# One-hot matrices by one comparison over 128x2048, from index rows stored with the chunks' offsets taken off

**Trace summary.** One profiled execution on the slowest core, in us unless ns is written; L12 is line 12 of the kernel. 1 busy time (PEld: TensorE's weight loads), 2 busy tenths in 40 slices (PEclk: granted clock), 3 DMA queues, 4 the chain that ended last, 5 costly groups with the idle time before them and its releaser, 6 DMA issues.

```text
span 1539.1 us, 96103 instructions
## 1 busy us (share of the span) xinstructions
PE 1494.3 (97%) x42363; PEld 1322.5 (86%) x42363; DVE 1391.9 (90%) x3287; ACT 944.7 (61%) x2882; POOL 758.7 (49%) x948
## 2 busy tenths in 40 slices
PE   6899999999999998999999999999999999999996
PEld 3567776766777677999999999999999999999996
DVE  7899999999999999589889989999999999899987
ACT  6677777777777764455555555555555555555553
POOL 2566766776676775444343434333433343343432
PEclk8999999999999999999999999999999999999999
DMA  6243434344444433000000000000000000000001
GB/s 230 55 90 90 90 90 95 92 95 104 108 105 105 93 76 115 4 15 12 15 15 14 13 15 15 13 14 15 15 13 14 15 14 13 15 15 13 14 15 17
DMA packets 170019, 75.61 MB, mean 49 GB/s; under 512 B 140728, under 2 KB 155232, under 8 KB 169600
## 3 DMA queue, kind: packets, MB, share of 16 engines
q1 hardware_dynamic: 168928, 69.38, 19.7%
q10 hardware_dynamic: 672, 0.09, 0.0%
HBM read 33.71 MB, written 11.60 MB: 29 GB/s over the span
## 4 chain that ended last, share of the span: by engine, by line
PE 89%; DVE 6%; issue 2%; ACT 2%; POOL 1%; ACTq 0%; DVEq 0%; POOLq 0%
PE psB L1502 34%; PE psA L1531 15%; PE psQ L1186 13%; PE psA L1536 7%; PE psQ L1228 7%; PE psO L1276 6%; PE psA L1164 2%; PE psB L1210 2%; DVE room L810 1%; PE psO L1264 1%; PE psB L1285 1%; DVE ss L832 1%; ACT front L524 1%; DVE oT L899 1%; POOL S L437 0%
## 5 line engine op out<-in xcount | busy, mean ns | idle before, releaser
L1502 PE MATMUL psB<-first,Wx 128*128 128x64 f16 x9216 | 291.2, 193 | 1.7 <-issue 0.7
L1531 PE MATMUL psA<-ts,Cp 128*128 128x64 f16 x8160 | 280.5, 193 | 7.5 <-ACT ts L1602 7.0
L1502 PE MATMUL psB<-first,Whh 128*128 128x64 f16 x9072 | 286.1, 193 | 0.5
L1502 PEld LDWEIGHTS psB<-first,Wx 128*128 128x128 f16 x9216 | 278.3, 98 | 2.9 <-issue 2.4
L1502 PEld LDWEIGHTS psB<-first,Whh 128*128 128x128 f16 x9072 | 273.6, 98 | 0.9 <-issue 0.9
L1186 PE MATMUL psQ<-Wx,front 128*128 128x512 f16 x1152 | 270.0, 385 | 3.9 <-DVE front L988 3.9
L1602 ACT ACTIVATE ts<-qst 128x256 f16<-128x256 f32 x192 | 80.1, 417 | 312.0 <-DVE qst L1717 312.0
L1531 PEld LDWEIGHTS psA<-ts,Cp 128*128 128x128 f16 x8160 | 255.9, 98 | 9.0 <-ACT ts L1602 8.0
L1186 PEld LDWEIGHTS psQ<-Wx,front 128*128 128x128 f16 x1152 | 109.2, 99 | 124.7 <-issue 6.4
L810 DVE TENSOR_SCALAR room<-rows,lidx 128x512 f16<-128x512 f16 x256 | 182.4, 754 | 0.1
L1978 POOL TENSOR_TENSOR en<-rz,dn 128x256 f32<-128x256 f32 x64 | 46.6, 729 | 260.9 <-issue 258.3
(11 more groups left out here) (207 smaller groups left out, 3025.0 us busy)
## 6 DMA issues: line engine op xcount, KB each, us to landing
front<-in_x SPq DMA_DIRECT2D x32, 256.0 KB, 3.0
rows<-rows_dram SPq DMA_DIRECT2D x64, 128.0 KB, 2.9
out<-ot SPq DMA_DIRECT2D x508, 16.0 KB, 1.8
x<-x SPq DMA_DIRECT2D x29, 224.0 KB
Whh<-in_L_cond_W_qkv SPq DMA_DIRECT2D x12, 256.0 KB, 7.5
room<-in_L_cond_W_hh SPq DMA_DIRECT2D x12, 256.0 KB, 2.7
room<-in_L_cond_W_ih SPq DMA_DIRECT2D x12, 256.0 KB, 2.8
wih_dram<-room SPq DMA_DIRECT2D x12, 256.0 KB, 3.1
```

What stands on the lines that cost most here:

```text
L1502: last = mm(o, W_[:, i, c, g * PART:(g + 1) * PART], src[:, j, c, :], start=False, stop=False, skip_group_check=True)
L1531: mm(psF[:, s % 2, m, :], Cp[:, i, c, m * PART:(m + 1) * PART], ts_[:, 0, c, :], start=(c == 0 and m == 0 and i == 0), stop=False, skip_gr ...
```

**Old kernel.**

| | us |
|---|---|
| time, median of 3 (lowest to highest) | 1541.47 (1540.19 to 1542.42) |
| span of the profiled execution | 1539.1 |
| TensorE busy, whole span | 1494.3 (97%) |
| VectorE busy | 1391.9 (90%) |
| ScalarE busy | 944.7 (61%) |
| GpSimd busy | 758.7 (49%) |
| comparisons, L810, 256 of them | 182.4, mean 754 ns |
| matmuls L1186 (q, k and v), 1152 of them | 270.0, 385 ns each |
| DMA, whole execution | 75.61 MB |

**Computes.**

```python
x = x + _L0_cond_ref(x, cond_2048[:, None, :], ...)      # RMS norm, 16-head attention, projection
x = x + _L1_cond_ref(x, cond_2048, 1, 1)                 # sampling along the channels
x = x + _L2_cond_ref(cond_2048, x, ...)                  # GRU over the 64 tokens
x = x + _L3_cond_ref(cond_2048, cond_2048, x, ...)       # four-stage oscillator steps over the 64 tokens

# _L1: input is x, grid is cond (both 64 in the batch), L = 512
ix = (grid + 1.0) * 0.5 * (L - 1)
x0 = jnp.floor(ix)
w1 = ix - x0
i0c, i1c = clip(x0, 0, L - 1), clip(x0 + 1, 0, L - 1)
v0 = take_along_axis(input, i0c[:, None, :], axis=2)
v1 = take_along_axis(input, i1c[:, None, :], axis=2)
return (1 - w1)[:, None, :] * v0 + w1[:, None, :] * v1
```

**Modification.** The index rows are stored four times, once for each chunk, with the chunk's offset of 128 c taken off, so that one column with the partition number serves all four chunks. A load brings 4 x 512 values to each partition, and one comparison over 128x2048 builds the whole E of a batch element. The pieces of the builds that were placed apart are joined, each at one place. `dynamic_dma_scratch_size` is set to 2048.

```diff
-    lidx, gqk = sb("lidx", [PART, KC]), sb("gqk", [PART, 1])
+    lidx, gqk = sb("lidx", [PART, 1]), sb("gqk", [PART, 1])
...
-    rows = [sb(f"rows{u}", [PART, D], F16) for u in range(2)]
+    rows = [sb(f"rows{u}", [PART, KC, D], F16) for u in range(2)]
...
         def load_rows(p, b):
             need(sp, e_built, p.n * 2 + b - 1)
-            sp.dma_start(rows[b][:, :], rows_dram[bass.ds(p.n * 2 + b, 1), :].rearrange("a n -> (a n)")
-                         .partition_broadcast(PART)).then_inc(rows_in[b], 16)
+            sp.dma_start(rows[b][:, :, :].rearrange("p c n -> p (c n)"), rows_dram[bass.ds(p.n * 2 + b, 1), :, :]
+                         .rearrange("a c n -> (a c n)").partition_broadcast(PART)).then_inc(rows_in[b], 16)
...
-        nc.gpsimd.iota(lidx[:, :], pattern=[[PART, KC]], base=0, channel_multiplier=1,
+        nc.gpsimd.iota(lidx[:, :], pattern=[[0, 1]], base=0, channel_multiplier=1,
...
-        def build(p, b, chunks):
+        def build(p, b):
...
-            for k in chunks:
-                e = v.tensor_scalar(E_of(p, b)[:, k, :], rows[b][:, :], lidx[:, k:k + 1], None, ALU.is_equal)
-            if chunks[-1] == KC - 1:
-                e.then_inc(e_built, 1)
+            v.tensor_scalar(E_of(p, b).rearrange("p c n -> p (c n)"), rows[b][:, :, :].rearrange("p c n -> p (c n)"),
+                            lidx[:, 0:1], None, ALU.is_equal).then_inc(e_built, 1)
...
-            v.tensor_copy(i0h, i0).then_inc(rows_ready, 1)
+            for c in range(KC):
+                last = v.tensor_scalar(i0h[:, c, :], i0, 1.0, float(-c * PART), ALU.mult, ALU.add)
+            last.then_inc(rows_ready, 1)
...
         # slot
-            if tap and tap.n > 0:
-                build(tap, 0, (0,))
             if p := pair(-1):
                 low_qk(p, 0)
                 low_qk(p, 1)
             if tap:
-                build(tap, 0, (1, 2, 3) if tap.n > 0 else range(KC))
+                build(tap, 0)
...
-            if tap:
-                build(tap, 1, (0, 1))
             if p := pair(-2):
                 low_o(p)
             newton(i + 2, cols)
...
             if tap:
-                build(tap, 1, (2, 3))
+                build(tap, 1)
...
         # after the loop
-        build(N3, 0, (0,))
         low_qk(N1, 0)
         low_qk(N1, 1)
-        build(N3, 0, (1, 2, 3))
+        build(N3, 0)
         sums_qk(N0, 0)
         least(N1)
-        build(N3, 1, (0, 1, 2))
         sums_qk(N0, 1)
         means(QK, N0, None)
         newton(NP + 1, QK)
         scale_qk(N0)
-        build(N3, 1, (3,))
+        build(N3, 1)
...
-    nc = bacc.Bacc("TRN2", target_bir_lowering=False, num_devices=1)
+    nc = bacc.Bacc("TRN2", target_bir_lowering=False, num_devices=1, dynamic_dma_scratch_size=2048)
...
-    rows = nc.dram_tensor("rows_dram", (shape[0], shape[2]), F16, kind="Internal").ap()
+    rows = nc.dram_tensor("rows_dram", (shape[0], shape[2] // PART, shape[2]), F16, kind="Internal").ap()
```

More of the change, by code:

```diff
@@ L181, in attention_and_sampling @@
     iint = w1.bitcast(I32)
-    i0h = rows[0][0:B, :]
+    i0h = rows[0][0:B, :, :]
     psA, psB, psQ, psO = (banks[n] for n in ("psA", "psB", "psQ", "psO"))
@@ L344, in slot @@
                 sp.wait_ge(rows_ready, 1)
-                sp.dma_start(rows_dram, i0h).then_inc(rows_out, 16)
+                sp.dma_start(rows_dram.rearrange("b c n -> b (c n)"), i0h.rearrange("b c n -> b (c n)")).then_inc(rows_out, 16)
                 sp.wait_ge(rows_out, 16)
@@ L795, in scale_x @@
                             rsB[:, :].unsqueeze(1).broadcast_to([PART, KC, PART]), ALU.mult).then_inc(xr_done, 1)
-        def build(p, b, chunks):
[L798 to L808, removed]
-            for k in chunks:
-                e = v.tensor_scalar(E_of(p, b)[:, k, :], rows[b][:, :], lidx[:, k:k + 1], None, ALU.is_equal)
-            if chunks[-1] == KC - 1:
-                e.then_inc(e_built, 1)
+        def build(p, b):
+            dve.wait_ge(rows_in[b], p.n * 16 + 16)
+            if p.n < NP - 1:
+                need(dve, samp_done, p.n * 2 + b - 1)
+            elif b == 1:
+                for u in range(2):
+                    dve.wait_ge(wih_out[u], 3 * KC // 2 * 16)
+            if p.n == 0:
+                dve.wait_ge(consts, 3)
+                dve.wait_ge(cp_lo, KC)
+                dve.wait_ge(wo_lo, KC)
+            v.tensor_scalar(E_of(p, b).rearrange("p c n -> p (c n)"), rows[b][:, :, :].rearrange("p c n -> p (c n)"),
+                            lidx[:, 0:1], None, ALU.is_equal).then_inc(e_built, 1)
         def means(cols, qk, x):
@@ L1130, in _ @@
         weigh_taps(N3, 1)
-        build(N2, 0, range(KC))
+        build(N2, 0)
         low_p(N0, 0)
         low_p(N0, 1)
-        build(N2, 1, (0,))
+        build(N2, 1)
         residual(N1)
-        build(N2, 1, (1, 2, 3))
         weigh_taps(N2, 0)
         low_o(N0)
-        build(N1, 0, range(KC))
+        build(N1, 0)
         weigh_taps(N2, 1)
-        build(N1, 1, range(KC))
+        build(N1, 1)
         residual(N0)
         weigh_taps(N1, 0)
-        build(N0, 0, range(KC))
+        build(N0, 0)
         weigh_taps(N1, 1)
-        build(N0, 1, range(KC))
+        build(N0, 1)
         dve.wait_ge(S_["th_done"], 1)
```

**Forecast.** TensorE sets the pace in the loop, so VectorE savings count only where TensorE waits, one place per slot. Sum: 1541.5 - 5.5 (loop) + 1 (index operations) = 1537 us, range 1530 to 1543.

**Outcome.** The kernel needs nearly the same time, 0.25% less.

The changed kernel takes 1537.7 us (median of 11 runs, 1534.41 to 1541.77), the kernel before 1541.55 us in the same runs. The ratio is 0.9975 with a 95% interval of 0.9964 to 0.9987, that is 3.8 us less (2.0 to 5.5 us by the interval).

The account below looks back on a forecast made before the run.

Parts of the forecast that it names:

- 5.5 us gained in the loop: In the loop over the pairs, 0.24 us lost per slot over 28 slots with a tap; 6.7 us at most, 5.5 counted.
- 1 us lost to the index operations: In slot 2, three more index operations add about 2 us to VectorE, of which 1 us counts on the path.
- nothing after the loop: At the end, where VectorE is on the chain, moved builds save and cost about 1 us each; nothing put down.
- the place of the comparisons: In each slot, two comparisons of 1.57 us ahead of the low half of oT start the projection 0.24 us late.
- the prediction's 6.7 at most: In the loop, the upper limit of the gain from moving the comparison, over 28 slots with a tap: 6.7 us.
- One over 2048 should fall between 1.2 and 3.3 us: VectorE's joined comparison: between four comparisons at the shortest of 300 ns (1.2 us) and at the 815 ns median (3.3 us).
- The strongest rival: In the loop, larger loads and a comparison holding up GpSimd delay sampling 0.3 us a slot, 9 us: 1545 us; slower 0.14.
- the moved builds save and cost about 1 us each: At the end, where VectorE is on the chain, the moved builds' saving and cost, about 1 us each, counted as nothing.
- The loads: Row loads grow from 128 KB to 512 KB, landing in 4 to 5 us, issued a slot ahead; DMA share about 0.58.

**Why the prediction was right in its sum, and what of it was wrong.**

The prediction was 1537 us, and the time is 1537.7 us. It had three terms: 5.5 us gained in the loop, 1 us lost to the index operations, nothing after the loop. The traces give 4.4 us gained, 2.7 us lost and 2.2 us gained. The sum is close by luck in part: the loop gave 1.1 us less than forecast, the index operations cost 1.7 us more, and the 2.2 us after the loop, put at nothing, made up for most of both.

**The main cause is the place of the comparisons, and it was named rightly.** The prediction said that TensorE sets the pace, that VectorE's work counts only where TensorE waits for it, and that this is one spot of each slot: the low half of oT stood behind two comparisons of 1.57 us, so that the output projection started 0.24 us late. With those two comparisons moved behind it and nothing else changed, a slot went from 17.94 to 17.69 us, the 26 slots from pair 5 to pair 31 from 466.50 to 461.25 us, and the kernel to a ratio of 0.9973 (0.9963 to 0.9983), as much as the whole change with 0.9975. Of the 103 us that VectorE no longer works, the loop shows no gain beyond that. The prediction read a slot of before as 17.65 us; measured from pair to pair it was 17.94.

**What it did not see is that most of the 1.57 us was itself a wait.** The two comparisons took 1.31 and 0.34 us. The first started with GpSimd's subtraction for the low half of x (L466) and ended 0.15 us after it (kernel before, timeline, then the two comparisons in ns, min/median/max):

```profile
328.74 1.17 POOL L466 TENSOR_TENSOR front<-front 128x512 f16<-128x512 f32 x1
```

```profile
L810 DVE TENSOR_SCALAR room<-rows,lidx x2: 341/824/1308, 328.8 to 330.0; 128x512 f16<-128x512 f16 x2
```

So TensorE's 0.24 us a slot had two remedies. One is the place, as above. The other is GpSimd's order: with the joined comparison at the old place and GpSimd's subtraction made to start after it, a slot took 17.69 us too.

**The loop gave 4.4 us and not 5.5.** Most slots of the changed kernel are 17.69 us, and 26 such slots would have given 6.6 us, close to the prediction's 6.7 at most (for 28 slots). But two are 18.0 and one is 18.71 us. In that one, TensorE's group of twelve matmuls breaks off after two and goes on 0.85 us late, with nothing that it waits for (timeline of the changed kernel):

```profile
326.06 0.60 PE L1178 MATMUL psQ<-Wx,front 128*128 128x512 f16 x2
...
327.52 2.32 PE L1178 MATMUL psQ<-Wx,front 128*128 128x512 f16 x10 [0.85 <-issue]
```

With the large loads alone (and the larger store and scratch size that go with them) no slot was held up; the kernels with joined comparisons all had one to three such slots, and the one in which only the comparisons were moved has smaller ones, with small loads. What holds TensorE up there stays open.

**"One over 2048 should fall between 1.2 and 3.3 us" was wrong.** The bounds were four times the shortest and four times the median of a comparison over 512. It took 0.70 us at the shortest, 0.746 at the median. Four times the shortest (300 ns) counts the fixed part of an instruction four times: 0.30 us for 512 and 0.70 us for 2048 are, by two points, about 0.17 us fixed and 0.13 us for 512 values. And the median of 815 ns was mostly waiting for GpSimd (a comparison over 512 with no GpSimd operation beside it took 0.34 us at the median), so four times the median counts that wait four times. Of the 256 comparisons of before, 148 took more than 0.7 us, and every one of these ended 0.15 us after a GpSimd operation. The Trainium skill, page "VectorE: DVE Perf Modes", section "The TRN2 errata — SBUF-src ops pay a fixed extra latency per instruction", gives 693 ns for a copy of 2048 bf16 values in the fastest mode and a fixed part of about 150 cycles. The trace's 0.70 us, for a comparison of f16 values, agrees.

**The strongest rival had the turn-taking the wrong way round.** It said that larger loads and a longer comparison that holds up GpSimd would delay the sampling, 0.3 us a slot. The comparison does hold up GpSimd: with it under way, GpSimd's scaling of the attention weights (L437) takes 1.44 us and not 1.04. But TensorE didn't wait for that: most slots are 17.69 us. What matters is the other direction: a comparison that starts together with GpSimd's subtraction of 1.15 us takes 1.70 us and not 0.70. With the joined comparison left at the old place, in front of the low half of oT, just that happened in each slot: 18.15 us a slot and a ratio of 1.0048. With GpSimd's subtraction made to start after the comparison it took 0.74 us again, and the slot 17.69 us. So the change would have been slower with one line left where it was. The Trainium skill, page "SBUF — State Buffer", section "Who interferes with whom", states this as an exclusive lock on a port pair: of a `tensor_scalar` in a 2-port mode and a GpSimd operation, the one that issues first has the pair for the whole instruction and the other is blocked. By that rule 1.15 us of GpSimd and 0.70 us of comparison would be 1.85 us if the comparison came second, by my estimate. The trace has 1.70 us, counted from the start, and the comparison ends 0.55 us after GpSimd's operation, so part of its own time seems to run during the wait.

**Nothing after the loop, because "the moved builds save and cost about 1 us each", was wrong.** TensorE waited 1.66 us and 0.36 us for the comparisons of the last pair, four of them in 3.31 and in 2.33 us. They stand at the same place in both kernels. The first four ended at 611.59, 612.42, 613.15 and 614.12 us, each 0.15 us after a GpSimd operation had ended: each waited for GpSimd anew. Joined they wait once at most and take 1.17 and 0.74 us, and both waits of TensorE are gone: 2.2 us. With the comparison moved in the loop alone, this stretch stayed at 67.85 us. That they waited for GpSimd is read from the times of the records; no run moved GpSimd's operations there. The chain of waits of before shows both waits as "issue", which the prediction passed over; the comparison that ended 0.1 us ahead of the matmuls was the thing to look for.

**1 us on the path out of 2 us of index operations was wrong in both numbers.** Each takes 1.26 us or a little more, the three more are 3.7 us, and the path got 2.7 us longer; with one index operation in place of four, those 2.7 us came back in the trace, and the ratio was 0.9957 (0.9944 to 0.9971). The one operation of before had its 1.26 us in the trace. Here too most of the time looks like waiting: each of the four ended 0.28 us after a GpSimd operation (at 55.13, 56.43, 57.61 and 58.80 us; GpSimd's at 54.85, 56.15, 57.34 and 58.52). No run tested that with GpSimd idle.

**The loads were judged rightly.** They land in 4.1 us (4 to 5 estimated), the DMA share in the loop is 0.54 from 200 to 400 us and 0.57 from 200 to 500 (0.58 estimated), and with the loads alone made large the ratio was 1.0005 (0.9993 to 1.0018).

**What to carry to other kernels.**

Where TensorE is full, look for the one spot in the slot at which it starts late, and see what stands ahead of its input in the other engine's order: moving that by a few lines gave here all that a fifth less of the engine's work gave (193 to 153 us in 200). Before a VectorE operation from SBUF to SBUF is priced, look at what GpSimd does at that moment: the same comparison took 0.70 us or 1.70 us. Several short operations can each wait for GpSimd where one long one waits once. And what prepares a larger job once has a price of its own: here 2.7 us in the set-up against 4.4 us gained in 26 slots.

**What the runs showed of the hardware.**

- A comparison of f16 values over 128x2048 takes 0.70 us at the shortest, over 128x512 0.30 us; where no GpSimd operation ran beside it, 0.74 to 0.75 and 0.34 us.
- A comparison and a GpSimd tensor_tensor take turns. Started together, the comparison took 1.70 us and GpSimd's operation its usual 1.15 us; started 0.16 us after the comparison, GpSimd's L437 took 1.44 us, not 1.04. The wait is part of the operation's own time in the trace and is not shown as idle time. In the kernel before, all 148 comparisons over 128x512 that took more than 0.7 us ended 0.15 us after a GpSimd operation; over 128x2048, the 52 of over 1 us in the kernel with the joined comparison at the old place ended 0.55 us after one.
- The low half of oT, a VectorE operation with one input in PSUM, was not stretched: it took 0.68 to 0.69 us with GpSimd's L466 beside it or not. A VectorE tensor_tensor over 128x33 with both inputs in SBUF was: 0.76 us, started 0.44 us into GpSimd's 1.15 us and ended 0.05 us after it, against 0.18 us elsewhere.
- 45 GB/s more of DMA (99 to 144 GB/s from 200 to 500 us) with loads of 512 KB in place of 128 KB changed no slot by more than 0.04 us.
